# A graph network of four layers on one core: half of the first layer's V projection moved from the scatter loop into the stage of K and the key comparisons

## The chip, the cores and the metric

The kernel runs on one core of one Trainium2 chip. The metric is the device time of one execution in microseconds (us); the time before is the median of three runs.

## The reference, cut to what matters

Four graph layers follow each other on x (512 nodes, 512 features) with 16384 edges (`src`, `dst`, `edge_weight`); after each one comes a residual and a layer norm. Only the head of the first layer is touched by the change:

```python
bias = jnp.full((n, n), NEG)
bias = bias.at[diag, diag].set(0.0)
bias = bias.at[dst, src].set(edge_weight)        # the last edge of a pair of nodes wins
qkv = x @ Wqkv.T + bqkv
q, k, v = jnp.split(qkv, 3, axis=-1)             # 8 heads of 64
scores = einsum('hnd,hmd->hnm', q, k) / sqrt(64)
attn = softmax(scores + bias[None], axis=-1)
out = einsum('hnm,hmd->hnd', attn, v)
...
```

The later layers use the number of edges from each node to each other node (x summed over the edges), so the kernel builds two 512 x 512 matrices from the edge list: the counts and the edge weights.

## The kernel before, in words

Everything is float32 but the one-hot matrices of the edges, which are bfloat16. 512 is cut into `NB` = 4 blocks of 128. Each engine has its own program written out by hand, and the engines wait for each other by semaphores. TensorE writes into eight PSUM banks: four named `banks` and four named `ring`. The ring's order is a list (`ring_order`), which gives each product a position (`POS`) and says who empties it; `ring_banks` gives each product its bank. A product's first matmul waits until the one before it in its bank has been copied out (`claim`).

The start of the kernel has these stages:

- **Q** (`QT`, L1321): four products of four matmuls, between transposes of the edge codes.
- **K with the key comparisons** (L1372 and `compare`, L1361 and L1365): four products `KT` of four matmuls (passes) each. After every pass stand two comparisons, 32 in all. A comparison puts two banks full of distances between edge keys, and VectorE reduces each with one maximum (L938), which finds out whether a later edge has the same pair of nodes. Comparison p waits until VectorE has reduced comparison p - 2 (`pair_taken`). Beside it ScalarE and GpSimd make one-hot matrices (`early_hots`, L622, L624, L479).
- **The scatter loop**: 16 chunks of four groups. A group (`group`, L1399 and L1402) is two bfloat16 matmuls for counts and two float32 matmuls for weights in bank q. ScalarE copies the counts out (L652), GpSimd adds them into `A_SD` (L475), VectorE clears and folds the weights into `W_SD` (L964, L971), and makes the one-hot matrices for chunk c + 2 (L920, L927, and from chunk 12 on L859 as well) in between. Group g waits until VectorE has folded group g - 4 (`group_folded`). In the middle of chunks 0 to 12 TensorE also makes two score tiles (`beside`, L1385), which ScalarE copies out into `probs` (L592).
- **V** (`value_pass`, L1409): x @ Wv is made of 16 passes, 4 for each of 4 blocks. One pass stands behind each of chunks 0 to 11, and the last four behind chunk 15. ScalarE copies a finished block to `VB`, GpSimd adds its bias after the loop (L508).
- **The first attention**: `BD` turns `W_SD` (it waits for `bias_built`, which VectorE gives at the end of the loop), VectorE takes the row minima (L1028), ScalarE the exponentials (L686), TensorE turns the probabilities (L1289) and multiplies them with `VB` (L1462).

Of the kernel before, what the change touches and what calls it, by code (L numbers as in the profile page):

```python
# [15 lines left out]
NB = N // P  # L16
# [8 lines left out]
NI = NG // GI  # L25
# [6 lines left out]
AHEAD = 3  # L32
# [3 lines left out]
R = 4  # L36
# [2 lines left out]
STAT_SLOTS = 4  # L39

UNIT_HEADS = [0, 2, 1, 3, 4, 6, 5, 7]
LATER_TURNED = {1: 2, 2: 3}
INSIDE = [[("K", 1), ("Q", 0)], [("K", 2), ("Q", 1)], [("K", 3), ("V", 0)], [("Q", 2), ("Q", 3), ("V", 1)],
          [("V", 2)], [("V", 3)], [], []]
# [8 lines left out]
def beside_scatter():  # L53

    return [[("S", 2 * (c // NB), c % NB), ("S", 2 * (c // NB) + 1, c % NB)] for c in range(NI)]


def ring_order():
    order = []

    def add(stage, index, engine):
        order.append(((stage,) + tuple(index), engine))

    for b in range(NB):
        add("QT", (b,), "A")
    for b in range(NB):
        add("KT", (b,), "A")
    for c, names in enumerate(beside_scatter()):
        for name in names:
            add(name[0], name[1:], "A")  # L70
        for b in range(NB):
            if c == min(b * NB + NB - 1 + AHEAD, NI - 1):
                add("V", (b,), "A")
    for b in range(NB):
        add("BD", (b,), "AD"[b % 2])
    for h in range(H):
        for b in range(NB):
            add("PT", (h, b), "AD"[b % 2])
        if 2 <= h < 2 + NB:
            add("AD", (h - 2,), "D")  # L80
    for b in range(NB):
        add("OT", (b,), "A")
    for b in range(NB):
        add("WO", (b,), "D")
    for b in range(NB + 1):
        if b < NB:
            add("HT", (b,), "A")
        if b:
            add("W1", (b - 1,), "D")
    for b in range(NB + 1):  # L90
        if b:
            add("BETA", (b - 1,), "A")
        if b < NB:
            add("X1T", (b,), "A")
        if b:
            add("ALPHA", (b - 1,), "D")
    for b in range(NB):
        add("SUM", (b,), "D")
    for b in range(NB // 2):
        add("X2T", (b,), "A")  # L100
    add("KT2", (0,), "A")
    for b in range(NB):
        add("QT2", (b,), "A")
        if b in LATER_TURNED:
            add("X2T", (LATER_TURNED[b],), "A")
    for u in range(NU):
        for p in range(H // 2):
            add("ST", (u, p), "D")
    for b in range(NB // 2, NB):
        add("WO2", (b,), "D")  # L110
    for b in range(NB // 2, NB):
        add("HT2", (b,), "A")
    for f in range(2 * NB):
        add("FT", (f,), "A")
    for b in range(NB):
        add("FF", (b,), "D")
    for b in range(NB + 1):
        if b < NB:
            add("X3T", (b,), "A")
        if b:  # L120
            add("Z1", (b - 1,), "D")
    for b in range(NB):
        add("NST", (b,), "A")
    for b in range(NB):
        add("Z2", (b,), "D")
    return order
# [10 lines left out]
def ring_banks():  # L137
    claims = [name for name, _ in ORDER]
    for b in range(NB):
        claims.remove(("V", b))  # L140
        claims.insert(claims.index(beside_scatter()[b * NB + AHEAD][0]), ("V", b))
    bank_at, before, last_in, turn, held = {}, {}, {}, 0, None
    for name in claims:
        if name[0] == "S":
            turn += turn % R == held
        elif name[0] != "V":
            turn = POS[name] - (POS[("ST", 0, 0)] if POS[name] >= POS[("ST", 0, 0)] else 0)
        bank_at[name] = turn % R
        held = turn % R if name[0] == "V" else held if name[0] == "S" else None
        before[name] = last_in.get(turn % R)  # L150
        last_in[turn % R] = name
        turn += 1
    return bank_at, before
# [8 lines left out]
def gnn_program(nc, a, out):  # L162

    ctx = ExitStack()
    with ctx:
# [13 lines left out]
        VB = sb("VB", [P, NB, D])  # L179
# [183 lines left out]
        def bank_of(name):  # L363
            return ring[RING_BANK[name]]
# [209 lines left out]
        def _(act):  # L574
# [13 lines left out]
            def evac(name, dst, bias=None, scale=1.0, func=ACT.Identity, src=None):  # L588
                wait_full(act, name)
                src = bank_of(name)[:, :] if src is None else src(bank_of(name))  # L590
                if bias is None:
                    ins = act.activation(dst, src, ACT.Copy, scale=scale)  # L592
                else:
                    ins = act.activation(dst, src, func, bias=bias, scale=scale)
                ins.then_inc(act_emptied, 1)
# [30 lines left out]
            for c in range(2, EARLY):  # L626
                early_hots(c)
                if c % 3 == 1:
                    evac(("KT", c // 3 - 1), KB[:, c // 3 - 1, :], bias=col[:, 1, c // 3 - 1:c // 3])
            evac(("KT", NB - 1), KB[:, NB - 1, :], bias=col[:, 1, NB - 1:NB])  # L630

            def widen(slot_, hot_, ready, lap):

# [9 lines left out]
                evac(name, probs[:, k, :])  # L643

            def take_value(c):
                if c >= 0 and c % NB == NB - 1:
                    evac(("V", c // NB), VB[:, c // NB, :])

            def take_counts(g, q):
                act.wait_ge(group_full, g + 1)  # L650
# [623 lines left out]
        def _(pe):  # L1274
# [77 lines left out]
            def compare(p):  # L1352
# [13 lines left out]
                                            rows_r[part, e + P:e + 2 * P], start=True, stop=True)  # L1366
                last.then_inc(pair_full, 1)

            for b in range(NB):
                t = claim(("KT", b))  # L1370
                for k in range(NB):
                    last = nc.tensor.matmul(t[:, :], cols(WA[:, 1, :, :], k, b), XT[:, k, :], start=(k == 0),  # L1372
                                            stop=(k == NB - 1))
                    if k == NB - 1:
                        last.then_inc(ring_full, 1)
                    for p in range(2):
                        compare((b * NB + k) * 2 + p)
            pe.wait_ge(loads["wv0"], 16)
            wait_emptied(pe, ("KT", NB - 1))

            def beside(c):
# [22 lines left out]
                last.then_inc(group_full, 1)  # L1404

            def value_pass(c):
                b, k = c // NB, c % NB
                t = claim(("V", b)) if k == 0 else bank_of(("V", b))
                last = nc.tensor.matmul(t[:, :], cols(XT, k, b), WA[:, 2, k, :], start=(k == 0), stop=(k == NB - 1))  # L1409
                if k == NB - 1:  # L1410
                    last.then_inc(ring_full, 1)

            for c in range(AHEAD):
                beside(c)
# [1 line left out]
            with pe.If(wide < 1):  # L1416
                for c in range(NI):
                    pe.wait_ge(*src_hot_at(c))
                    for q in range(GI):
                        hots(c + 1, c * GI + q + 1)  # L1420
                        group(c * GI + q, q, c % 2, src_hot_of(c))
                        if q == 1 and c + AHEAD < NI:
                            beside(c + AHEAD)
                    if c < NI - NB:
                        value_pass(c)
                for c in range(NI - NB, NI):
                    value_pass(c)
            with pe.Else():
                for c in range(NI):
# [275 lines left out]
```

## Time and profile before

| | |
|---|---|
| time, three runs | 486.81, 492.05, 492.12 us, median 492.05 us |
| the profiled execution | 487.07 us, its span 485.3 us |
| TensorE busy | 454.4 us (94%), mean granted clock 0.989 |
| VectorE busy | 310.7 us (64%) |
| ScalarE, GpSimd busy | 190.5 us (39%), 140.9 us (29%) |
| K and the key comparisons | 28.16 to 56.83 us of the span |
| scatter loop on TensorE | 60.62 to 137.9 us, the last four V passes to 141.35 us |

The span is the part of the execution that the profile covers; 1.8 us of the profiled execution lie outside it. In the rows below, PE is TensorE's matmuls, PEld its weight loads, DVE VectorE, ACT ScalarE, POOL GpSimd and SP SyncE; L12 is a line of the kernel; the granted clock is given as a share of the full one. A pass is recorded as two matmuls ("x2").

### The profile page before, as it was taken

The numbers are of one execution on the slowest core, as the hardware profiler recorded it, in microseconds if no ns is written. First come the engines' busy times: TensorE is split into PE (matmuls) and PEld (weight loads), VectorE is DVE, ScalarE is ACT, GpSimd is POOL, SyncE is SP. The second block draws the span as 40 slices with busy tenths as digits, with TensorE's granted clock in tenths as the row PEclk, the third lists the DMA queues.
The fourth block names the chain that finished last, engine by engine and source line by source line (L and its number), as shares of the span: only waits on it lengthen the run. The fifth ranks groups of instructions, "written<-read, shape, count | busy, mean of one in ns | idle before, by whom it ended". The sixth has DMA issues, their size and how long they took to land.

```text
span 485.3 us, 7060 instructions
## 1 busy us (share of the span) xinstructions
PE 454.4 (94%) x2281; PEld 283.6 (58%) x2281; DVE 310.7 (64%) x648; ACT 190.5 (39%) x377; POOL 140.9 (29%) x155
## 2 busy tenths in 40 slices
PE   5999999999688999999999999999999999999995
PEld 2532366665567999444444888656754886444442
DVE  7789989898959778469405237848996300664015
ACT  3489566755439772222110353514231331011010
POOL 4099144433461008100001717454600620000000
PEclk9999999999888999999999999999999999999999
DMA  7800000000027005165400000002004000000002
GB/s 256 303 0 0 1 3 1 2 2 1 2 90 259 1 2 186 75 248 187 130 21 0 1 1 0 0 1 88 0 2 173 1 1 0 1 0 0 0 1 86
DMA packets 13602, 25.82 MB, mean 53 GB/s; under 512 B 896, under 2 KB 1280, under 8 KB 13568
## 3 DMA queue, kind: packets, MB, share of 16 engines
q1 hardware_dynamic: 13568, 25.38, 14.9%
q8 instruction: 20, 0.33, 0.3%
q14 instruction: 14, 0.11, 0.1%
HBM read 24.33 MB, written 1.05 MB: 52 GB/s over the span
## 4 chain that ended last, share of the span: by engine, by line
PE 79%; DVE 12%; ACT 3%; issue 2%; POOL 1%; DVEq 1%; DMA 0%; POOLq 0%; SPq 0%; ACTq 0%
PE ring L1283 30%; PE banks L1462 6%; PE banks L1402 5%; PE ring L1289 4%; DVE HH L938 3%; PE banks L1564 3%; PE banks L1555 3%; PE ring L1596 3%; PE banks L1596 3%; PE ring L1580 3%; PE banks L1520 2%; PE ring L1321 2%; PE ring L1409 2%; PE ring L1385 2%; PE ring L1372 2%
## 5 line engine op out<-in xcount | busy, mean ns | idle before, releaser
L1283 PE MATMUL ring<-G,WA 128*128 128x512 f32 x160 | 70.3, 594 | 1.5 <-ACT WA L592 0.9
L1283 PEld LDWEIGHTS ring<-G,WA 128*128 128x128 f32 x160 | 29.8, 190 | 36.8 <-issue 35.4
L475 POOL TENSOR_TENSOR A_SD<-A_SD,HH 128x128 f32 x64 | 32.5, 508 | 56.3 <-ACT HH L652 48.3
L1402 PE MATMUL banks<-RB,WB 128*128 128x128 f32 x256 | 45.4, 303 | 0.0
L606 ACT ACTIVATE sd<-mv,eps 128x1 f32<-128x1 f32 x32 | 9.4, 294 | 82.4 <-DVE mv L1088 82.4
L511 POOL TENSOR_TENSOR RB<-X,vec 128x512 f32<-128x512 f32 x8 | 10.0, 1273 | 99.8 <-DVE X L1110 72.2
L1114 DVE TENSOR_TENSOR HH<-ring,RB 128x512 f32<-128x512 f32 x10 | 6.9, 692 | 48.6 <-PE ring L1283 48.6
L1402 PEld LDWEIGHTS banks<-RB,WB 128*128 128x128 f32 x256 | 37.1, 206 | 0.0
L1228 DVE TENSOR_REDUCE G<-ring 128x256 f32<-128x2048 f32 x8 | 18.3, 2292 | 27.9 <-PE ring L1580 27.9
L592 ACT ACTIVATE WA<-ring 128x512 f32<-128x512 f32 x40 | 23.1, 591 | 30.6 <-PE ring L1289 30.6
L938 DVE TENSOR_REDUCE HH<-banks 128x6 f32<-128x768 f32 x32 | 28.4, 951 | 1.7 <-PE banks L1365 1.4
L1462 PE MATMUL banks<-VB,WA 128*128 128x64 f32 x256 | 29.4, 274 | 0.0
L1462 PEld LDWEIGHTS banks<-VB,WA 128*128 128x128 f32 x256 | 29.1, 192 | 0.0
L652 ACT ACTIVATE HH<-banks 128x128 f32<-128x128 f32 x64 | 17.6, 279 | 24.0 <-PE banks L1402 22.8
L927 DVE TENSOR_TENSOR RB<-X,HH 128x256 f32<-128x256 bf16 x56 | 26.5, 473 | 0.0
L686 ACT ACTIVATE G<-G,nmax 128x512 f32<-128x512 f32 x32 | 22.9, 716 | 5.8 <-DVE nmax L1028 5.7
L557 POOL TENSOR_TENSOR G<-G 128x1024 f32<-128x1024 f32 x7 | 16.4, 2349 | 29.5 <-DVE G L1245 16.7
L1118 DVE SCALAR_TENSOR_TENSOR HH<-ring,rc,RB 128x512 f32<-128x512 f32 x8 | 6.0, 751 | 29.3 <-PE ring L1283 29.3
L1028 DVE CUSTOM_DVE_ANT_0 G<-G,WA 128x512 f32<-128x512 f32 x32 | 22.2, 732 | 1.9 <-ACT WA L592 1.8
L1114 DVE TENSOR_TENSOR RB<-ring,vec 128x512 f32<-128x512 f32 x8 | 5.5, 690 | 26.3 <-PE ring L1283 26.3
L1283 PE MATMUL ring<-WB,WA 128*128 128x512 f32 x48 | 21.0, 594 | 0.7 <-ACT WA L767 0.7
L920 DVE TENSOR_TENSOR X<-iota,HH 128x256 bf16<-128x256 bf16 x56 | 18.6, 331 | 4.8 <-issue 4.8
(208 smaller groups left out, 944.5 us busy)
## 6 DMA issues: line engine op xcount, KB each, us to landing
WA<-in_wqkv SPq DMA_DIRECT2D x2, 1024.0 KB, 8.7
WB<-in_wo SPq DMA_DIRECT2D x2, 1024.0 KB, 8.0
WC<-in_w SPq DMA_DIRECT2D x2, 1024.0 KB, 7.7
G<-in_w SPq DMA_DIRECT2D x1, 2048.0 KB, 13.0
G<-in_w SPq DMA_DIRECT2D x2, 1024.0 KB, 6.9
WA<-in_xT SPq DMA_DIRECT2D x4, 256.0 KB, 4.1
WA<-in_wqkv SPq DMA_DIRECT2D x4, 256.0 KB, 4.6
vec<-in_g SPq DMA_DIRECT2D x4, 256.0 KB, 8.1
```

The source lines that it names most:

```text
L475: pool.tensor_tensor(win, win, cnt_g[:, q, :, :], ALU.add).then_inc(group_added, 1)
L592: ins = act.activation(dst, src, ACT.Copy, scale=scale)
L686: act.activation(probs[:, k, :], probs[:, k, :], ACT.Exp, bias=nmax[:, k:k + 1], scale=-1.0, accum_out=row_sums[:, k:k + 1]).then_inc(exp_ ...
L920: dve.tensor_tensor(dst_hot[:, c % 2, q, :, :], iota_2[:, :, :], keys.rearrange("p (n j) -> p n j", n=1).broadcast_to([P, P, 2]), ALU.is_e ...
L927: dve.tensor_tensor(weight_hot[:, c % 2, q, :, :], dst_hot[:, c % 2, q, :, :], weights.rearrange("p (n j) -> p n j", n=1).broadcast_to([P, ...
L938: dve.tensor_reduce(later_of[:, 2 * (p % 2):2 * (p % 2) + 2, p // 2, :], bank_all[:, p % 2 * 2:p % 2 * 2 + 2, 0:3 * P].rearrange("p r (c e ...
L1028: dve.tensor_tensor_reduce(out=probs[:, k, :], in0=probs[:, k, :], in1=B_DS[:, b, :], scale=-1.0, scalar=3.0e38, op0=ALU.add, op1=ALU.min, ...
L1283: last = nc.tensor.matmul(t[:, :], lhs(k), rhs_(k), start=(k == 0), stop=(k == n_k - 1))
L1289: last = nc.tensor.transpose(t[:, k * P:(k + 1) * P], block_of(k), ident[:, :])
L1402: last = nc.tensor.matmul(weights, src_wide[:, slot_, q, :, j], weight_hot[:, slot_, q, :, j], start=False, stop=(j == 1), skip_group_chec ...
L1462: last = nc.tensor.matmul(bank[b][:, g * HD:(g + 1) * HD], probsT[g % 2][:, m, b * P:(b + 1) * P], VB[:, m, g * HD:(g + 1) * HD], start=(m ...
L1596: last = nc.tensor.matmul(t, cols(w1, k, f % NB), XT[:, k, half * UN:(half + 1) * UN], start=(k == 0), stop=(k == NB - 1))
```

## The change

Blocks 0 and 1 of V are made between the passes of K: behind the second and the fourth pass of each K product (and their comparisons) stands one pass of V, eight in all. Blocks 2 and 3 stay in the scatter loop: their passes stand behind chunks 1, 3, 5, 7 and 9, 11, 13, 14. The other chunks have none, and none is left behind chunk 15. The wait for the V weights (`wv0`) moves ahead of the first pass of V. ScalarE copies block 0 out between the early one-hots (at c = 7) and block 1 behind the last K product. The ring's order and its banks follow.

```diff
+LATER_VALUES = {2: [1, 3, 5, 7], 3: [9, 11, 13, 14]}
...
     for b in range(NB):
         add("KT", (b,), "A")
+        if b % 2:
+            add("V", (b // 2,), "A")
...
                 if c % 3 == 1:
                     evac(("KT", c // 3 - 1), KB[:, c // 3 - 1, :], bias=col[:, 1, c // 3 - 1:c // 3])
+                if c == 7:
+                    evac(("V", 0), VB[:, 0, :])
             evac(("KT", NB - 1), KB[:, NB - 1, :], bias=col[:, 1, NB - 1:NB])
+            evac(("V", 1), VB[:, 1, :])
...
             def take_value(c):
-                if c >= 0 and c % NB == NB - 1:
-                    evac(("V", c // NB), VB[:, c // NB, :])
+                for b, at in LATER_VALUES.items():
+                    if c == max(at):
+                        evac(("V", b), VB[:, b, :])
...
+            def value_part(b, k):
+                t = claim(("V", b)) if k == 0 else bank_of(("V", b))
+                last = nc.tensor.matmul(t[:, :], cols(XT, k, b), WA[:, 2, k, :], start=(k == 0), stop=(k == NB - 1))
+                if k == NB - 1:
+                    last.then_inc(ring_full, 1)
+
             for b in range(NB):
                 t = claim(("KT", b))
                 for k in range(NB):
...
                     for p in range(2):
                         compare((b * NB + k) * 2 + p)
-            pe.wait_ge(loads["wv0"], 16)
+                    if b == 0 and k == 0:
+                        pe.wait_ge(loads["wv0"], 16)
+                    if k % 2:
+                        value_part(b // 2, b % 2 * 2 + k // 2)
             wait_emptied(pe, ("KT", NB - 1))
...
             def value_pass(c):
-                b, k = c // NB, c % NB
-                t = claim(("V", b)) if k == 0 else bank_of(("V", b))
-                last = nc.tensor.matmul(t[:, :], cols(XT, k, b), WA[:, 2, k, :], start=(k == 0), stop=(k == NB - 1))
-                if k == NB - 1:
-                    last.then_inc(ring_full, 1)
+                for b, at in LATER_VALUES.items():
+                    if c in at:
+                        value_part(b, at.index(c))
...
                         if q == 1 and c + AHEAD < NI:
                             beside(c + AHEAD)
-                    if c < NI - NB:
-                        value_pass(c)
-                for c in range(NI - NB, NI):
                     value_pass(c)
```

## Rows read from the trace of the kernel before

**Rows 1.** Chain that ended last, in the comparison stage: start, length, engine, output, line

```profile
31.71 1.05 PE ring L1372 x2
...
33.08 1.84 DVE HH L938 x2
34.96 0.28 PE banks L1361 x2
...
35.30 1.05 PE ring L1372 x2
```

**Rows 2.** Waits, 28 to 60.6 us: who waited for whom, total us, times, longest

```profile
ACT KB L594 <- PE ring L1372: 4.8, 2, 4.4
...
PE banks L1361 <- DVE HH L938: 1.9, 8, 0.5
```

**Rows 3.** The same chain in the first scatter chunk: one V pass

```profile
64.51 0.86 PE ring L1409 x2
```

**Rows 4.** Windows of chunks 2, 13, 14: length, busy PE, PEld, DVE, ACT, POOL, PEclk, DMA

```profile
69.79:74.38 4.59, 4.59 (x32) 3.10 (x31) 4.32 (x18) 2.92 (x7) 2.12 (x4) 1.00 0.02 5
...
123.07:128.59 5.52, 3.21 (x25) 2.56 (x26) 5.11 (x18) 2.82 (x9) 2.29 (x4) 1.00 0.02 3
128.59:134.25 5.66, 4.43 (x24) 3.93 (x25) 4.82 (x17) 1.90 (x5) 2.14 (x4) 0.58 0.00 1
```

**Rows 5.** Groups by line, 60.6 to 97.4 us: clears on DVE, count copies on ACT

```profile
L652 ACT ACTIVATE HH<-banks 128x128 f32<-128x128 f32 x32 | 8.9, 279 | 11.3 <-PE banks L1402 10.5
...
L964 DVE SCALAR_TENSOR_TENSOR W_SD<-banks,W_SD 128x128 f32 x30 | 8.6, 287 | 1.1 <-ACT HH L652 0.8
```

**Rows 6.** VectorE's timeline: first clear of chunks 2, 3, 9, 10, 14; one L859

```profile
71.83 0.28 DVE L964 SCALAR_TENSOR_TENSOR W_SD<-banks,W_SD 128x128 f32 x1
...
76.43 0.28 DVE L964 SCALAR_TENSOR_TENSOR W_SD<-banks,W_SD 128x128 f32 x1
...
105.93 0.29 DVE L964 SCALAR_TENSOR_TENSOR W_SD<-banks,W_SD 128x128 f32 x1
...
111.22 0.29 DVE L964 SCALAR_TENSOR_TENSOR W_SD<-banks,W_SD 128x128 f32 x1
...
115.52 0.69 DVE L859 TENSOR_TENSOR X<-iota,HH 128x1024 bf16<-128x1024 bf16 x1
...
133.26 0.29 DVE L964 SCALAR_TENSOR_TENSOR W_SD<-banks,W_SD 128x128 f32 x1
```

**Rows 7.** Waits, 60 to 141 us (the scatter loop)

```profile
PE banks L1399 <- DVE W_SD L971: 5.4, 10, 1.3
DVE X L920 <- issue: 4.8, 14, 0.4
DVE W_SD L964 <- ACT HH L652: 1.8, 5, 0.5
```

**Rows 8.** Timelines of VectorE and of GpSimd, 101 to 103 us

```profile
101.21 0.28 DVE L920 TENSOR_TENSOR X<-iota,HH 128x256 bf16<-128x256 bf16 x1
...
102.34 0.55 DVE L920 TENSOR_TENSOR X<-iota,HH 128x256 bf16<-128x256 bf16 x1
...
102.29 0.45 POOL L475 TENSOR_TENSOR A_SD<-A_SD,HH 128x128 f32 x1 [0.36 <-ACT HH L652]
```

**Rows 9.** Timelines of TensorE and of VectorE at the end of the loop

```profile
137.91 3.59 PE L1409 MATMUL ring<-WA 128*128 128x512 f32 x8
...
140.66 0.29 DVE L971 TENSOR_TENSOR W_SD<-W_SD,banks 128x128 f32 x1
142.79 0.87 DVE L1028 CUSTOM_DVE_ANT_0 G<-G,WA 128x512 f32<-128x512 f32 x1 [1.84 <-ACT WA L592]
```

**Rows 10.** Windows elsewhere, columns as in rows 4

```profile
10.00:15.00 5.00, 3.87 (x24) 1.95 (x23) 4.69 (x18) 2.56 (x4) 0.00 (x0) 1.00 1.04 393
25.00:30.00 5.00, 5.00 (x20) 1.94 (x18) 3.55 (x4) 3.69 (x5) 4.77 (x3) 1.00 0.00 0
...
144.00:146.00 2.00, 0.66 (x4) 0.42 (x4) 1.97 (x6) 1.14 (x3) 0.79 (x1) 1.00 0.99 371
```

More of the change, by code:

```diff
@@ L70, in ring_order @@
             add(name[0], name[1:], "A")
-        for b in range(NB):
-            if c == min(b * NB + NB - 1 + AHEAD, NI - 1):
+        for b in range(NB // 2, NB):
+            if c == min(max(LATER_VALUES[b]) + AHEAD, NI - 1):
                 add("V", (b,), "A")
@@ L140, in ring_banks @@
         claims.remove(("V", b))
-        claims.insert(claims.index(beside_scatter()[b * NB + AHEAD][0]), ("V", b))
+        if b in LATER_VALUES:
+            claims.insert(claims.index(beside_scatter()[LATER_VALUES[b][0] + AHEAD][0]), ("V", b))
+        else:
+            claims.insert(claims.index(("KT", 2 * b)) + 1, ("V", b))
     bank_at, before, last_in, turn, held = {}, {}, {}, 0, None
@@ L145, in ring_banks @@
             turn += turn % R == held
-        elif name[0] != "V":
+        elif name[0] == "V":
+            held = turn % R if name[1] in LATER_VALUES else None
+        elif name[0] != "KT":
             turn = POS[name] - (POS[("ST", 0, 0)] if POS[name] >= POS[("ST", 0, 0)] else 0)
         bank_at[name] = turn % R
-        held = turn % R if name[0] == "V" else held if name[0] == "S" else None
+        if name[0] not in ("V", "S"):
+            held = None
         before[name] = last_in.get(turn % R)
```

## Prediction

> **What bounds the kernel now.** I read the chain of waits first, then the windows chunk by chunk, then the timelines of VectorE and TensorE side by side, and last the waits. The change touches two stages, and each has to be read by itself; that TensorE is busy for most of the span says nothing about either.
>
> In the comparison stage the chain repeats one pattern eight times. From the K pass at 31.71 to that at 35.30 [rows 1] is one cycle of 3.59 us: a K pass on TensorE (1.05), the first comparison behind it, two reductions on VectorE (1.84), and the last comparison of the next pass, which could not start before the reductions were through. The reader is to see that a cycle holds two K passes and only one is on the chain. It is the even one (k = 0, 2). The odd one lies beside VectorE's two reductions. TensorE's idle time in the whole stage is 1.9 us [rows 2], so the stage is nearly balanced: VectorE's reductions fill it, and TensorE has hardly any room.
>
> In the scatter loop the chain runs through TensorE up to 98 us, with a V pass of 0.86 us in each chunk [rows 3], and a window of chunk 2 shows TensorE busy for 4.59 of 4.59 us [rows 4]. That invites the reading that TensorE sets the pace. The count of instructions speaks against it: up to 97.4 us ScalarE has copied the counts of 32 groups, VectorE has only started the clear of 30 [rows 5]. VectorE is behind and falls further behind. It had its input long before it used it, so a chain that steps from VectorE to ScalarE there follows a release that came at the same moment and was not needed. VectorE's clears start at 71.83 in chunk 2 and at 105.93 in chunk 9 [rows 6]: 34.10 us for seven chunks, 4.87 each, against 4.59 that TensorE needs. What VectorE waits for in the whole loop is 1.8 us on ScalarE, five times, at the loop's two ends, and 4.8 us that are its own loads of a window word [rows 7]. TensorE, once its lead of four groups is used up, waits for the folds: 5.4 us [rows 7]. So VectorE paces the loop from about the first chunk to the last, and its own length is its own work.
>
> **The change part by part.** The sum is made against the profiled execution (487.07 us, span 485.3); that lies 5.0 us under the median of 492.05, near the fastest run. I carry the difference over to the median.
>
> Eight V passes in the comparison stage: each stands behind the comparisons of an odd pass, so between the comparison at 34.96 and the K pass at 35.30 [rows 1]. That is on the chain, not beside the reductions. The next comparison and so the next two reductions start later by the whole pass, 0.86 us [rows 3]. Eight times 0.86 is +6.9 us. The eighth stands behind the last comparison, where VectorE's reductions and weight one-hots run on, but TensorE's six score tiles come next and the first group behind these, and they were already nearly as late as VectorE; I count it in full. Lower bound: all of TensorE's 1.9 us of waiting [rows 2] is absorbed, 5.0. Upper bound: a pass costs what a K pass costs here, 1.05 [rows 1], 8.4.
>
> The Trainium skill bears on that last difference. A K pass between comparisons takes 1.05 us where a V pass between scatter groups takes 0.86 [rows 1, 3]. The page TensorEngine Tiling (Array Packing), under Key Properties, says that a change of tiling mode drains the engine, and comparisons use 32 rows where passes use 128. By that rule a V pass next to a K pass brings no new change of mode, and the sum is 6.9; were each pass to pay its own, it would be 8.4.
>
> The wait for the V weights: DMA is idle from 25 to 30 us [rows 10], so they are there, 0. It stands in front of the second K pass, and what is queued behind it is the whole stage.
>
> ScalarE's copies of blocks 0 and 1: two instructions, moved out of the loop. ScalarE will wait at c = 7 for the later K and V products, and the one-hots of chunks 8 to 11 queue behind that wait. Before, it had 4.4 us to spare in front of the last K copy [rows 2], and these one-hots are needed only from chunk 8 on, so 0. The score tile that falls into block 1's bank needs its copy, which follows the V pass by less than the two tiles ahead of it take: 0, at most 0.6.
>
> Passes gone from the scatter loop: chunks 0, 2, 4, 6, 8, 10 lose one, 13 and 14 gain one. TensorE's chunk falls from 4.59 to 3.73 us, VectorE's work does not change, and VectorE paces. Directly 0. TensorE will be held in step by the folds from early on, not from chunk 8. What can change is how GpSimd's additions fall on VectorE's instructions: an L920 took 0.28 us by itself and 0.55 while GpSimd added [rows 8]. For chunks in step there are rows to go by: from 105.93 to 133.26 are five chunks with four L859 of 0.61 each (0.69 less the overlap) [rows 6], (27.33 - 2.44) / 5 = 4.98 us; out of step they took 4.87. Seven chunks (1 to 7) would then go from 4.87 to 4.98, +0.8. Bounds: the fastest chunk took 4.60 and the slowest 5.29 [rows 6]. Over thirteen chunks with a mean of 4.91 that is -4.0 to +4.9; I take +0.8, as it comes from the same condition, TensorE in step.
>
> The four passes behind chunk 15: TensorE made them from 137.91 on, while VectorE folded until 140.95 [rows 9]. They held up `BD` by 0.4 us at most, and the copy of block 3 stood on ScalarE ahead of the first `BD` copy. The first row minimum at 142.79 can come 0.5 us earlier. In their place TensorE stands idle for 3 us ahead of `BD`, which may cost clock: I take -0.3, between -0.5 and +2.5 (a lower clock from `BD` until the product with V, an estimate of half of the 5 us of matmuls there). V passes behind chunks 13 and 14 lie where TensorE has 2.3 us idle in a chunk [rows 4]: 0, up to 0.7 if the clock is low. GpSimd's bias additions to V come behind the count additions as before, ahead of their use: 0. No DMA and no SyncE instruction moves.
>
> Sum: 6.9 + 0.8 - 0.3 = +7.4 us. 485.3 + 7.4 = 492.7 span, 494.5 time; with the median's 5.0 us, 499.5. That is 1.5% slower, and about 2% is what a measurement of this kernel can tell from no change.
>
> **The rivals.**
>
> TensorE paces the loop after all, as the chain has it up to 98 us. Then chunks 0, 2, 4 and 6 give back 0.86 each, -3.4, and the comparison stage still costs 6.9: 492.05 + 6.9 - 3.4 - 0.3 = 495.2. For it: the full windows of TensorE [rows 4]. Against it: rows 5 and 7. Chance 0.12.
>
> The passes are hidden in the comparison stage, which means that the chain there is wrong, and the loop and its tail give back 3.4 + 3.4: 485.2. Against it are the 1.9 us of idle time in that stage [rows 2]. Chance 0.04; with all one-hot conflicts gone as well, 481, faster by over 2%: 0.02.
>
> Slower by over 2%: the clock. Place: the chunks without a V pass. TensorE is busy there for 3.73 of 4.98 us, 75%. If that lets the granted clock fall to the lower level of 1.2 GHz, such a chunk needs up to twice 3.73, 7.5 us (an estimate by doubling), against 4.98 on VectorE: about 2.5 us a chunk, less a lead of some 1 us. Six such chunks add 9: 508. It decides when busy shares near 75% are no longer enough. For it: chunk 13 was busy for 3.21 of 5.52 us, 58%, and the clock fell behind it to 0.58 in the mean [rows 4]. Against it: 3.87 of 5.00 us, 77%, ran at 1.00 [rows 10], and neighbouring chunks have a V pass and are at 92%. The page TensorE: Matmul & The Clock Gate, under What's actually happening, says the chip grants the clock by how busy TensorE has lately been; that speaks for this rival, and the trace agrees as far as chunk 13 goes. Chance 0.13. The same end is reached by the forecast's own mechanism with slow chunks throughout (+4.9 in place of +0.8): 0.05.
>
> The change does not do what it says: a bank handed on late in the ring holds up K or the score tiles, and the comparison stage grows by more than the passes. By the order of banks each has been copied out before. At most 0.6 more: 500. Chance 0.03.
>
> **How the numbers follow.** Forecast 0.61, at 499.5 with bounds of its own from 491 to 502. Faster by over 2% is 0.02. Slower by over 2% (beyond 501.9) is 0.13 + 0.05 = 0.18. The rest, 0.80, is within 2%. For eight in ten, the low end reaches past the rival at 495.2 and allows for a median at the level of the fastest run, 491; the high end is 504, past the slow chunks, short of the clock.
>
> **What the profile would show.** The cycle of the comparison stage at 4.45 us in place of 3.59, with V passes on the chain and VectorE idle by 0.86 at each; first group at 67.4 in place of 60.62; VectorE's reductions still 0.9 each. VectorE without waits in the loop, 4.9 to 5.0 us a chunk, from the first clear of chunk 2 to the last fold as long as before (69.1 us) to within 2; TensorE waiting for folds from chunk 1 or 2 on. Granted clock 1.00 up to chunk 12. First row minimum near 150. I am wrong if VectorE's loop gets shorter by over 3 us (something in TensorE's pace did hold it), if the comparison stage grows by under 5 us, or if the clock falls in the loop.

## The result, and the profile after

| | before | changed |
|---|---|---|
| time, median of six runs | 487.58 us (486.81 to 492.12) | 495.56 us (493.49 to 497.09) |
| profiled execution, its span | 487.07, 485.3 us | 497.09, 495.3 us |
| mean granted clock | 0.989 | 0.988 |

The ratio is 1.015, with a 95% interval of 1.0114 to 1.0187: the change makes the kernel slower by 1.5%. The forecast was 499.5 us and +1.5% (+7.4 us). Three more runs of the kernel before brought its median down from 492.05 to 487.58, so the level was off; the difference (8.0 us between the medians) was near.

The two traces are best compared at five marks, each the first or last instruction of its kind (us of the span):

| mark | before | changed | later by | added since the mark before |
|---|---|---|---|---|
| first scatter group on TensorE | 60.62 | 68.07 | 7.45 | 7.45 |
| last fold starts on VectorE | 140.66 | 149.06 | 8.40 | 0.95 |
| first row minimum | 142.79 | 150.88 | 8.09 | -0.31 |
| first product with V | 152.48 | 162.49 | 10.01 | 1.92 |
| end of the span | 485.3 | 495.3 | 10.0 | 0.0 |

Everything behind the first product with V takes as long as before. The profiled execution is the longest of the changed kernel's six, 1.5 us above their median, so its 10.0 us are more than the 8.0 between the medians. The first three rows add up to 8.09; whether a usual execution of the changed kernel has the 1.92 of the fourth as well is not shown, as no trace of one was kept. Each stage below is told from the traces.

The chain that ended last in the comparison stage of the changed kernel, to be laid beside rows 1 (start, length, engine, output, line; L1384 is V's pass, L1391 K's, L951 the reduction):

```profile
31.73 1.06 PE ring L1384 x2
32.78 0.86 PE ring L1391 x2
33.64 0.23 PE banks L1374 x4
33.95 1.83 DVE HH L951 x2
35.83 0.28 PE banks L1374 x2
36.17 1.05 PE ring L1384 x2
```

The cycle is 36.17 - 31.73 = 4.44 us where it was 3.59 [rows 1], with V's pass on the chain in front of K's. The two together take 1.92; the K pass behind it is down from 1.05 to 0.86. In the waits of this stage (28 to 67.2 us: who waited for whom, total us, times, longest) VectorE waits for comparisons eight times, 7.7 us; before it did so once, 1.4 us. TensorE's own waiting has not been used up but has grown from 1.9 us [rows 2] to 4.2:

```profile
DVE HH L951 <- PE banks L1378: 7.7, 8, 1.5
...
PE banks L1374 <- DVE HH L951: 4.2, 8, 0.5
```

Both engines wait for each other in turn. Behind the last V pass the chain has 0.6 us that the forecast left out. It goes through ScalarE:

```profile
62.83 1.07 PE ring L1384 x2
...
63.92 0.48 ACT VB L601
...
65.73 0.59 ACT G L601
66.36 1.61 PE ring L1407 x3
```

ScalarE has to copy block 1 of V, then widen a one-hot matrix, and only then copies the first score tile; TensorE's fifth score tile (L1407) wants that tile's bank.

In the loop the waits of VectorE and TensorE (67 to 150 us) answer to rows 7. TensorE waits more for the folds (9.1 in place of 5.4 us), VectorE hardly more for ScalarE (3.2 in place of 1.8, of which 1.9 is the first clear, waiting for the late first group):

```profile
PE banks L1421 <- DVE W_SD L984: 9.1, 18, 1.6
...
DVE W_SD L977 <- ACT HH L665: 3.2, 5, 1.9
```

Windows of 5 us (length, busy PE, PEld, DVE, ACT, POOL, PEclk, DMA share, GB/s) show TensorE 72 to 97% busy between 80 and 130 us, with the granted clock at 1.00. Between 60 us and the product with V it is at the lower level, 1.2 GHz, only behind chunk 14 (from 142 us) and once more ahead of the product with V (156 to 162 us):

```profile
110.00:115.00 5.00, 4.29 (x29) 2.98 (x30) 4.58 (x17) 2.93 (x8) 1.90 (x5) 1.00 0.02 5
...
120.00:125.00 5.00, 3.58 (x25) 2.29 (x25) 4.55 (x16) 1.20 (x4) 1.39 (x4) 1.00 0.00 0
```

### The profile page after: what moved, and what is told of

The parts are those of the page before. It is cut to its first block, busy times and chain, and to the rows that moved or that the text cites. A ratio compares the mean times of both kernels' runs of the same rounds, so it can differ in the third digit from the quotient of the medians.

```text
span 495.3 us, 7060 instructions
## 1 busy us (share of the span) xinstructions
PE 454.9 (92%) x2281; PEld 283.0 (57%) x2281; DVE 312.2 (63%) x648; ACT 191.3 (39%) x377; POOL 140.8 (28%) x155
## 3 DMA queue, kind: packets, MB, share of 16 engines
HBM read 24.33 MB, written 1.05 MB: 51 GB/s over the span
## 4 chain that ended last, share of the span: by engine, by line
PE 74%; DVE 14%; issue 4%; ACT 3%; DVEq 2%; POOL 1%; DMA 0%; POOLq 0%; SPq 0%; ACTq 0%
PE ring L1296 29%; PE banks L1479 6%; PE ring L1302 5%; PE banks L1581 3%; DVE HH L951 3%; PE banks L1572 3%; PE ring L1613 3%; PE banks L1613 3%; PE ring L1597 3%; DVE W_SD L977 2%; DVE X L933 2%; PE ring L1384 2%; PE banks L1537 2%; PE ring L1334 2%; PE banks L1424 2%
## 5 line engine op out<-in xcount | busy, mean ns | idle before, releaser
L1424 PE MATMUL banks<-RB,WB 128*128 128x128 f32 x256 | 44.1, 296 | 0.0
L1424 PEld LDWEIGHTS banks<-RB,WB 128*128 128x128 f32 x256 | 35.6, 198 | 0.0
L951 DVE TENSOR_REDUCE HH<-banks 128x6 f32<-128x768 f32 x32 | 28.4, 951 | 7.7 <-PE banks L1378 7.7
L940 DVE TENSOR_TENSOR RB<-X,HH 128x256 f32<-128x256 bf16 x56 | 25.4, 454 | 0.0
L933 DVE TENSOR_TENSOR X<-iota,HH 128x256 bf16<-128x256 bf16 x56 | 20.0, 357 | 4.9 <-issue 4.9
L1302 PE MATMUL ring<-ident,G 128*128 128x128 f32 x128 | 18.9, 303 | 3.9 <-ACT G L699 3.8
L977 DVE SCALAR_TENSOR_TENSOR W_SD<-banks,W_SD 128x128 f32 x64 | 18.6, 290 | 5.7 <-ACT HH L665 3.2
```

Of the source, the lines that this page charges most:

```text
L933: dve.tensor_tensor(dst_hot[:, c % 2, q, :, :], iota_2[:, :, :], keys.rearrange("p (n j) -> p n j", n=1).broadcast_to([P, P, 2]), ALU.is_e ...
L940: dve.tensor_tensor(weight_hot[:, c % 2, q, :, :], dst_hot[:, c % 2, q, :, :], weights.rearrange("p (n j) -> p n j", n=1).broadcast_to([P, ...
L951: dve.tensor_reduce(later_of[:, 2 * (p % 2):2 * (p % 2) + 2, p // 2, :], bank_all[:, p % 2 * 2:p % 2 * 2 + 2, 0:3 * P].rearrange("p r (c e ...
L977: dve.scalar_tensor_tensor(out=win, in0=group_bank[q][:, 0, :, :], scalar=0.0, in1=win, op0=ALU.is_equal, op1=ALU.mult).then_inc(bias_clea ...
L1302: last = nc.tensor.transpose(t[:, k * P:(k + 1) * P], block_of(k), ident[:, :])
L1424: last = nc.tensor.matmul(weights, src_wide[:, slot_, q, :, j], weight_hot[:, slot_, q, :, j], start=False, stop=(j == 1), skip_group_chec ...
```

## The experiments

Each is an edit of the kernel before or of the changed kernel, timed beside runs of the kernel before. Marks as in the table above; they and the span are of one profiled execution, the ratio is of all timed ones:

| run | first group | first group to last fold | to row minimum | to product with V | span | ratio of times to before |
|---|---|---|---|---|---|---|
| before | 60.62 | 80.04 | 2.13 | 9.69 | 485.3 | 1 |
| changed | 68.07 | 80.99 | 1.82 | 11.61 | 495.3 | 1.015 |
| v_one_block | 64.03 | 80.04 | 2.28 | 9.54 | 488.7 | 1.008 (1.006 to 1.0101) |
| v_after_even | 67.09 | 80.73 | 1.82 | 9.96 | 492.4 | 1.0169 (1.0141 to 1.0196) |
| v_between_pair | 64.43 | 80.75 | 2.02 | 9.77 | 489.7 | 1.0128 (1.0101 to 1.0155) |
| v_all_behind | 60.61 | 81.90 | 12.43 | 10.67 | 502.7 | 1.0265 (1.0244 to 1.0286) |
| counts_thin | 60.64 | 76.30 | 2.35 | 9.50 | 481.6 | 0.9915 (0.9884 to 0.9946) |
| v_tail_inside | 60.62 | 79.80 | 1.82 | 10.50 | 485.5 | 1.001 (0.999 to 1.003) |
| v_tail_bias | 60.60 | 79.81 | 1.89 | 9.50 | 484.6 | 0.9986 (0.9962 to 1.0009) |
| v_twice | 60.64 | 85.38 | 2.19 | 10.42 | 491.7 | 1.0109 (1.0062 to 1.0157) |
| after_again | 68.03 | 81.09 | 1.82 | 11.49 | 495.2 | 1.016 (1.0115 to 1.0205) |
| bias_early | 68.04 | 81.01 | 1.82 | 9.79 | 493.6 | 1.0142 (1.0098 to 1.0186) |
| counts_bf16 | 60.60 | 78.81 | 1.82 | 9.79 | 484.2 | 0.9914 (0.9881 to 0.9948) |

**v_one_block**: one block in the comparison stage.

```diff
-LATER_VALUES = {2: [1, 3, 5, 7], 3: [9, 11, 13, 14]}
+LATER_VALUES = {1: [0, 1, 2, 3], 2: [4, 5, 6, 7], 3: [8, 9, 10, 11]}
...
-                    if k % 2:
+                    if k % 2 and b < 2:
                         value_part(b // 2, b % 2 * 2 + k // 2)
```

(The ring's order and ScalarE's copies follow.)

> The changed kernel with only block 0 of V between the K passes (four passes, in its first half); blocks 1 to 3 stand one pass behind each of chunks 0 to 11, none behind chunk 15. Theory A (each pass in the comparison stage lies on its chain, the scatter loop is paced by VectorE and returns nothing): first scatter group 3.4 us later than before (near 64.1 us), loop as long as before within 1 us, time 3 to 4 us above before (about +0.7%). Theory B (what costs is the first group's start behind ScalarE, or the bank order, and not the passes): the comparison stage grows by the same 6.8 us as with eight passes or by nothing. Theory C (the emptier chunks 0, 2, 4, 6 of the changed kernel gave some of it back): this one loses as much as the changed kernel, since its chunks 0 to 11 are full again.

Four passes, four times 0.86: the first group starts at 64.03, 3.41 us later than before. It waits for VectorE there, not for ScalarE (the bracket names who ended the wait of 0.36 us):

```profile
64.03 0.27 PE L1420 MATMUL banks<-X,G 128*128 128x128 bf16 x2 [0.36 <-DVE RB L926]
```

The loop has the length of before to 0.01 us. 490.54 us against 487.05 is +3.5. So a pass costs its full length in this stage (theory A), and theories B and C are out.

**v_after_even**: the passes behind the even K passes.

```diff
-                    if k % 2:
+                    if k % 2 == 0:
                         value_part(b // 2, b % 2 * 2 + k // 2)
```

(ScalarE's copies and the ring's order follow: each block of V comes out ahead of the K product beside it.)

> The changed kernel with its eight passes behind the even passes of K (k = 0, 2) in place of the odd ones. Theory A1 (a cycle of two K passes holds one K pass, two comparisons and two reductions one after the other, whichever pass it is, so that the V pass lengthens the cycle wherever it stands between a comparison pair and a K pass; only which K pass lies on the chain changes): cycle 4.4 us as in the changed kernel, first group 0.5 to 1 us earlier as no V pass stands behind the last comparison (67.0 to 67.6 us), time 0.5 to 1 us under the changed kernel. Theory A2 (my prediction's reading, that the gap behind an even pass lies beside VectorE's two reductions and has 0.4 us of room): cycle 4.05 us, first group near 64.5 us, time 3 us under the changed kernel.

TensorE's timeline (start, length; the bracket is idle time and who ended it) from one late comparison to the next:

```profile
33.56 0.28 PE L1374 MATMUL banks<-G 32*128 32x256 bf16 x2 [0.53 <-DVE HH L951]
33.68 0.22 PE L1378 MATMUL banks<-G 32*128 32x128 bf16 x2
33.82 1.12 PE L1384 MATMUL ring<-WA 128*128 128x512 f32 x2
34.79 1.02 PE L1391 MATMUL ring<-WA 128*128 128x512 f32 x2
...
38.00 0.28 PE L1374 MATMUL banks<-G 32*128 32x256 bf16 x2 [0.53 <-DVE HH L951]
```

4.44 us a cycle again, as A1 has it. What the chain shows in rows 1 as "the even pass is on the chain, the odd one is beside the reductions" is not a property of the places. A long gap between comparisons makes that gap the one on the chain, and the other slides under the reductions. The first group is 1.0 us earlier than in the changed kernel, where it waited for TensorE's score tiles; here it waits for VectorE, as no V pass and no late copy stand behind the last comparison.

**v_between_pair**: the V pass between the two comparisons of an odd pass.

```diff
-                    for p in range(2):
-                        compare((b * NB + k) * 2 + p)
+                    compare((b * NB + k) * 2)
...
                     if k % 2:
                         value_part(b // 2, b % 2 * 2 + k // 2)
+                    compare((b * NB + k) * 2 + 1)
```

> The changed kernel with each of the eight passes between the two comparisons of an odd pass, in place of behind them. By the same count of steps (a K pass, a comparison and two reductions in a row) VectorE then reduces the first of the pair while TensorE makes the V pass: cycle 4.25 us or a little less in place of 4.44, which is about TensorE's own work (two K passes of 1.06, one V pass of 1.06 as it changes tiling as well, four comparisons of 0.27); first group near 66 us, time 1.5 to 2 us under the changed kernel. If TensorE's pass time alone decided (0.86 more in any place) it would be the changed kernel's time, and the first group near 68.

```profile
29.38 1.12 PE L1391 MATMUL ring<-WA 128*128 128x512 f32 x2
30.50 0.28 PE L1374 MATMUL banks<-G 32*128 32x256 bf16 x2
...
30.76 1.12 PE L1384 MATMUL ring<-WA 128*128 128x512 f32 x2
31.82 0.28 PE L1374 MATMUL banks<-G 32*128 32x256 bf16 x2
...
33.48 1.13 PE L1391 MATMUL ring<-WA 128*128 128x512 f32 x2
...
37.53 1.12 PE L1391 MATMUL ring<-WA 128*128 128x512 f32 x2
```

From the odd K pass at 33.48 to the next at 37.53 are 4.05 us, and TensorE's timeline has no idle time in it. The same eight passes cost 0.46 us each here (4.05 - 3.59) and not 0.86, though TensorE works longer on them: now V's pass takes 1.06 as well, from 30.76 to 31.82. The page TensorEngine Tiling (Array Packing) of the Trainium skill, under Key Properties, says a change of tiling mode drains the engine. The traces agree: a pass between comparisons takes 1.05, one behind another pass 0.86. I expected a cycle of 4.25 and the first group near 66; it starts at 64.43. The eighth pass ends ahead of the last comparison, so ScalarE's copy is no longer late either. The median is 492.6 us, 3 us under that of the changed kernel. The two were not timed side by side and the intervals of their ratios overlap; in the traces the first group is 3.64 us earlier.

**v_all_behind**: no V pass in the loop at all.

```diff
-                    if c < NI - NB:
-                        value_pass(c)
-                for c in range(NI - NB, NI):
+                for c in range(NI):
                     value_pass(c)
```

(The ring's order and banks and ScalarE's copies follow.)

> The kernel before with all 16 V passes behind chunk 15, so that no chunk has one. VectorE paces the loop: from the first group to VectorE's last fold 80.3 us as before, within 1.5 us (GpSimd's additions fall differently), and the 12 passes more behind the loop cost 12 x 0.86 = 10.3 us, time about +10 us. TensorE paces the loop up to 98 us (as the chain of waits has it): chunks 0 to 7 take 3.73 in place of 4.59, the loop is 7 us shorter or more, time +3 us. If the granted clock falls in chunks with TensorE at 75% busy, it shows here in chunks 0 to 11, and the loop is longer by 2 us or more for each such chunk.

```profile
85.00:90.00 5.00, 4.19 (x30) 2.84 (x28) 4.59 (x17) 3.03 (x7) 1.84 (x5) 1.00 0.01 3
```

TensorE is down to 84% busy and the loop is not 7 us shorter but 1.9 us longer, a little outside my 1.5. That ends the reading by which TensorE paces the loop. VectorE's chunks 2 to 8 take 5.0 to 5.2 us against 4.6 to 5.4 before. The clock stays at 1.00 in these chunks, so the rival of a falling clock has no place there. The time is 12.5 us over the kernel before: 10.3 from the twelve passes more behind the loop, 1.9 from the loop. (The span of 502.7 is of the slowest execution, at 504.54 us; the median is 499.56.)

**v_twice**: each V pass behind chunks 0 to 11 made twice.

```diff
-                last = nc.tensor.matmul(..., start=(k == 0), stop=(k == NB - 1))
+                if c < NI - NB:
+                    nc.tensor.matmul(t[:, :], cols(XT, k, b), WA[:, 2, k, :], start=(k == 0), stop=False)
+                last = nc.tensor.matmul(..., start=(k == 0 and c >= NI - NB), stop=(k == NB - 1))
```

> The kernel before with each V pass behind chunks 0 to 11 made twice (blocks 0 to 2 of V come out doubled). TensorE then needs 4.59 + 0.86 = 5.45 us a chunk. VectorE paced the loop before at 4.87 us: twelve chunks grow by 0.58 each, +7 us. TensorE paced it: +0.86 each, +10.3 us.

The other side of the same question. TensorE needs 5.45 us a chunk and now paces; this is how that looks in the waits:

```profile
DVE W_SD L964 <- ACT HH L652: 7.1, 22, 0.5
```

22 waits of VectorE for ScalarE's counts in place of five [rows 7]. The loop is 5.3 us longer, under both figures expected, and far from 10.3. Chunks 9 to 12 took 5.3 to 5.6 us before, so there was next to nothing to add in them, which the expectation had not seen; the nine in front of these grew by 5.0 us, from 43.95 to 48.98.

**counts_thin**: GpSimd adds 1 of 32 columns of each window of counts.

```diff
-                pool.tensor_tensor(win, win, cnt_g[:, q, :, :], ALU.add)
+                pool.tensor_tensor(win[:, :, 0:1], win[:, :, 0:1], cnt_g[:, q, :, 0:1], ALU.add)
```

> The kernel before with GpSimd's count additions cut to 1 of 32 columns of a window (the counts are wrong from here on, and start at one in place of zero so that all stays finite). If GpSimd's additions slow VectorE's instructions with two inputs in SBUF (0.55 in place of 0.28 us) and VectorE paces the loop: VectorE's chunk falls from 4.87 towards 4.5 us, until TensorE's own 4.59 us holds it in chunks 0 to 11; the loop from first group to last fold is 3 to 4 us shorter than 80.0, time -3 to -4 us. If the slow chunks have another cause: loop and time as before.

By line, 60 to 134 us (busy us, mean ns), first the kernel before, then this one:

```profile
L927 DVE TENSOR_TENSOR RB<-X,HH 128x256 f32<-128x256 bf16 x56 | 26.5, 473 | 0.0
L920 DVE TENSOR_TENSOR X<-iota,HH 128x256 bf16<-128x256 bf16 x56 | 18.6, 331 | 4.8 <-issue 4.8
L964 DVE SCALAR_TENSOR_TENSOR W_SD<-banks,W_SD 128x128 f32 x57 | 16.4, 288 | 1.7 <-ACT HH L652 0.8 <-issue 0.3
```

```profile
L927 DVE TENSOR_TENSOR RB<-X,HH 128x256 f32<-128x256 bf16 x56 | 23.7, 423 | 0.0
L964 DVE SCALAR_TENSOR_TENSOR W_SD<-banks,W_SD 128x128 f32 x61 | 17.8, 291 | 3.7 <-ACT HH L652 1.3 <-DVE W_SD L971 1.0 <-issue 0.4
...
L920 DVE TENSOR_TENSOR X<-iota,HH 128x256 bf16<-128x256 bf16 x56 | 15.9, 284 | 5.1 <-issue 5.1
```

The two instructions with both inputs in SBUF get faster, by 50 and 47 ns; the clear, with one input in PSUM, does not. The loop is 3.7 us shorter and the time 3.7 us less. Chunks 1 to 8 take 4.57 to 4.77 us, about TensorE's 4.59. So VectorE paced the loop, and GpSimd's additions were why it was slower than TensorE. The GPSIMD Engine Reference of the Trainium skill, under Specifications, has GpSimd's SBUF interfaces shared with VectorE and names instructions with two SBUF inputs; these rows agree.

**v_tail_inside**: the kernel before, with its last four V passes behind chunks 12, 13, 14 and 14.

```diff
-                    if c < NI - NB:
+                    if c < NI - 1:
                         value_pass(c)
-                for c in range(NI - NB, NI):
-                    value_pass(c)
+                    if c == NI - 2:
+                        value_pass(NI - 1)
```

(ScalarE's copy of block 3 moves with them.)

> The kernel before with its last four V passes behind chunks 12, 13, 14, 14 (TensorE waits for VectorE there) in place of behind chunk 15. Nothing in the comparison stage changes. If VectorE paces, the loop stays at 80.0 us to its last fold, and the first row minimum comes 0.3 to 0.5 us after it earlier than before (1.7 in place of 2.1 us behind the last fold's start); time -0.3 to -0.5 us, hardly to be told from before. If idle time of TensorE ahead of the turning of W_SD costs clock, the stage from the row minimum to the first product with V is longer than 9.7 us by 0.5 to 2, and the time is the same as before or worse.

The row minimum comes 0.3 us sooner behind the last fold, and the stage after it is 0.8 longer (the first row minimum took 1.68 us, beside GpSimd's additions of V's bias); the time is that of before (487.72 us). Taking TensorE's passes from behind the loop is worth nothing by itself.

**v_tail_bias**: that, and V's bias added to blocks 0 to 2 ahead of the counts of chunk 15.

```diff
-                with pool.Fori(0, NI) as i:
+                with pool.Fori(0, NI - 1) as i:
...
+                add_bias(range(NB - 1))
+                for q in range(GI):
...
+                    add_counts((NI - 1) * GI + q, q, base)
+                add_bias([NB - 1])
```

> As v_tail_inside, and GpSimd adds V's bias to blocks 0 to 2 ahead of the counts of chunk 15 (there VectorE's instructions have one input in PSUM and GpSimd has room) in place of behind them. If the bias additions slow the first row minima (0.87 and 1.03 us in place of 0.69), this gives another 0.5 us: time -0.8 to -1.0 us against before. If the row minima are slow for another reason, or the counts of chunk 15 now come too late, the same time as v_tail_inside.

The first three row minima take 1.02, 0.69 and 0.69 us where v_tail_inside has 1.68, 1.03 and 0.68, and the stage is 1.0 us shorter (9.50 against 10.50). 486.39 us, 1.3 less than v_tail_inside; against before the interval includes no difference.

**after_again**: the changed kernel once more.

> The changed kernel unaltered, for a second trace of it. Its first trace has 11.6 us from the first row minimum to the first product with V, where the kernel before has 9.7; the granted clock was 0.50 from 156 to 162 us of the span. If that belongs to the change (TensorE idle ahead of the turning of W_SD, V's bias additions later on GpSimd), this trace has 11 us or more again. If it is where the clock happened to fall in that execution, it has 9.6 to 10.5 us, and the span is 1 to 2 us under 495.3. The comparison stage (first group at 68.07) and the loop (81.0 us) come out the same to 0.1 us either way.

11.49 us from the row minimum to the product with V, 11.61 in the first trace, so the stage is not long by one accident. Both traces also have the clock near 0.50 from 142 to 144 us, and both are of the longest of their timed executions (497.09 and 496.98 us, medians 495.56 and 496.18). v_after_even and v_between_pair have the same scatter loop; in their traces the clock was low at V's pass behind chunk 13 and back at 1.00 at that behind chunk 14, and the stage took 9.96 and 9.77. So these two traces do not show that the length belongs to the change whatever the clock does.

**bias_early**: the changed kernel, and GpSimd adds the bias to blocks 0 and 1 ahead of the loop.

```diff
             pool.engine_nop().then_inc(group_added, GI)
+            pool.wait_ge(loads["bv0"], 16)
+            for b in range(2):
+                wait_emptied(pool, ("V", b))
+                pool.tensor_tensor(VB[:, b, :], VB[:, b, :], vec[:, slot["bv0"], :], ALU.add).then_inc(values_ready, 1)
...
-            for b in range(NB):
+            for b in range(2, NB):
```

> The changed kernel, and GpSimd adds V's bias to blocks 0 and 1 ahead of the loop, where it is idle, in place of behind it. If the bias additions slow VectorE's first row minima (in the changed kernel the third took 1.75 us, the fourth 0.69), the stage from the first row minimum to the first product with V is shorter by 1.0 to 1.5 us and the time by about as much, 494.5 us where the changed kernel has 495.6. If the clock alone made the stage long: no difference beyond where the clock falls.

The first three row minima of the changed kernel, and of this one, on VectorE's timeline:

```profile
150.88 1.11 DVE L1041 CUSTOM_DVE_ANT_0 G<-G,WA 128x512 f32<-128x512 f32 x1 [1.53 <-ACT WA L601]
152.63 1.03 DVE L1041 CUSTOM_DVE_ANT_0 G<-G,WA 128x512 f32<-128x512 f32 x1
153.59 1.75 DVE L1041 CUSTOM_DVE_ANT_0 G<-G,WA 128x512 f32<-128x512 f32 x1
```

```profile
150.87 0.69 DVE L1044 CUSTOM_DVE_ANT_0 G<-G,WA 128x512 f32<-128x512 f32 x1 [1.53 <-ACT WA L604]
152.21 0.69 DVE L1044 CUSTOM_DVE_ANT_0 G<-G,WA 128x512 f32<-128x512 f32 x1
152.82 0.69 DVE L1044 CUSTOM_DVE_ANT_0 G<-G,WA 128x512 f32<-128x512 f32 x1
```

3.89 us against 2.07: 1.82 us, and the stage is 1.7 us shorter, 9.79 in place of 11.49, though the clock was at 0.50 in part of it here too. But the two traces differ in more than the edit. Windows of 2 us at the end of chunk 14 (columns as above), first the changed kernel, then this one:

```profile
140.00:142.00 2.00, 0.49 (x5) 0.53 (x6) 1.96 (x6) 0.81 (x1) 0.56 (x1) 1.00 0.00 0
142.00:144.00 2.00, 2.00 (x6) 0.79 (x5) 1.21 (x5) 0.69 (x3) 0.90 (x2) 0.52 0.00 0
```

```profile
140.00:142.00 2.00, 0.50 (x5) 0.53 (x6) 1.96 (x6) 0.80 (x1) 0.54 (x1) 1.00 0.00 0
142.00:144.00 2.00, 2.00 (x15) 1.41 (x14) 1.21 (x5) 1.38 (x5) 0.92 (x2) 1.00 0.00 0
```

TensorE had done the same until 142 us; then the clock fell in the changed kernel and not here. So V's pass behind chunk 14 did not take longer here, and GpSimd's additions of chunk 15's counts started 1.1 us sooner. Part of the 1.8 us is that, and not the moved additions: in v_after_even and v_between_pair, whose counts were on time with all four bias additions behind them, the same three row minima took 2.85 and 2.66 us (1.14, 1.03, 0.68 and 0.95, 1.03, 0.68). By these rows, as an estimate, 0.6 to 0.8 us are the moved additions and the other 1.0 to 1.2 the late counts. That fits the timed gain, 0.9 us against the run beside it (496.18) and 0.3 against the changed kernel's first (495.56), within the intervals of both.

**counts_bf16**: v_tail_bias, with the counts handed to GpSimd as bfloat16.

```diff
-        cnt_g = hf[:, 256:768].rearrange("p (q b n) -> p q b n", q=GI, b=NB)
+        cnt_g = hf[:, 256:512].bitcast(BF16).rearrange("p (q b n) -> p q b n", q=GI, b=NB)
```

> As v_tail_bias, and ScalarE writes the counts of a group for GpSimd as bfloat16 (small whole numbers, so nothing is lost) in place of float32. If what blocks VectorE is the bytes that GpSimd reads, its additions fall under 0.45 us and the loop gets 1 to 2 us shorter than 79.8; time 1 to 2 us under v_tail_bias, and so under both kernels. If it is the time of an addition, which goes by elements: additions of 0.45 to 0.46 us, loop and time as v_tail_bias (486.4 us).

By line, first v_tail_bias, then this kernel:

```profile
L475 POOL TENSOR_TENSOR A_SD<-A_SD,HH 128x128 f32 x58 | 30.0, 518 | 52.9 <-ACT HH L661 46.1 <-POOL A_SD L475 6.7
...
L932 DVE TENSOR_TENSOR X<-iota,HH 128x256 bf16<-128x256 bf16 x56 | 18.5, 331 | 4.8 <-issue 4.8
```

```profile
L475 POOL TENSOR_TENSOR A_SD<-A_SD,HH 128x128 bf16 x60 | 28.5, 476 | 54.1 <-ACT HH L661 42.3 <-POOL A_SD L475 11.8
...
L932 DVE TENSOR_TENSOR X<-iota,HH 128x256 bf16<-128x256 bf16 x56 | 16.8, 300 | 4.4 <-issue 4.4
```

GpSimd's addition is down from 518 to 476 ns in the mean (the shortest from 452 to 422), VectorE's L932 from 331 to 300, and the loop from 79.8 to 78.8 us. 484.12 us: faster than the kernel before by 0.9%, and the one version here with all of the work in it whose interval lies below the kernel before. How much of it is the shorter addition and how much another alignment of the two engines, these rows do not tell.

## Why the prediction was right, and where a step was off

The sum was +7.4 us, the measured ratio 1.015 is +7.3 on 487.6, the medians are 8.0 apart, and the profiled pair shows +10.0. The mechanism was right for the two stages that the change touches; the stage behind them was wrong in the trace. Step by step, against the traces:

- **Eight passes on the chain of the comparison stage, +6.9.** Right. The cycle is 4.44 where 4.45 was forecast, and v_one_block shows the cost per pass, 3.41 / 4 = 0.85. The reading behind it was half right. I took the place behind an odd pass for the costly one; v_after_even shows the other to cost the same, and v_between_pair shows the place that costs half.
- **The score tile that waits for block 1's copy, "0, at most 0.6".** It was the upper end: 0.6, as the first group came at 68.07 and not 67.4 (67.5 by the forecast's own 60.62 + 6.9). I compared the copy with two score tiles and left out the 1.06 us of widening that ScalarE does behind the copy and ahead of the first score tile.
- **VectorE paces the loop; the loop returns nothing, +0.8.** Right, +0.95. Counting instructions on both sides of a supposed wait was the argument that held; the chain alone pointed to TensorE. v_all_behind, v_twice and counts_thin show it from three sides.
- **No passes behind chunk 15, -0.3, and the clock ahead of the product with V.** To the row minimum it was right, -0.31. The forecast put a low clock there into its upper bound only. From the fourth row minimum to the product with V the trace has 6.51 us where it was 5.88: 0.6 us of the 1.92. The chain ran before through 8 of TensorE's turning matmuls (1.27 us) at a granted clock of 1.00; here it runs through 16 (3.83 us) with the clock at 0.50 almost to their end. Six of the thirteen traces have the clock low up to the product with V (changed, after_again, bias_early, v_all_behind, v_twice, counts_bf16), and in all six this stretch takes 6.4 to 6.5 us; in the other seven it takes 5.9.
- **GpSimd's bias additions "as before, ahead of their use: 0", and V's pass behind chunk 14, "0, up to 0.7 if the clock is low".** This step failed in the profiled execution. The additions are ahead of their use, but not as before. V's pass behind chunk 14 met the low clock and took 1.71 us on the chain (below), so the counts of chunk 15 came later, and with them GpSimd's additions of V's bias, which run beside VectorE's first row minima. They began 0.12 us before the last fold; before the change, 1.27 us before it. From the first row minimum to the fourth are 5.10 us here and 3.81 before: 1.3 us of the 1.92. Against bias_early, whose first three take 0.69 each, the additions cost 1.8 us here and 0.5 before. I allowed the low clock for VectorE's folds alone and did not follow it to GpSimd. In v_after_even and v_between_pair, where the clock fell one chunk sooner, this step held. The chain of the changed kernel at the end of the loop, and GpSimd's timeline there and, last, in the kernel before:

```profile
141.51 0.28 PE banks L1421 x2
141.78 0.62 PE banks L1424 x4
142.40 1.71 PE ring L1384 x2
```

```profile
148.94 5.85 POOL L517 TENSOR_TENSOR VB<-VB,vec 128x512 f32<-128x512 f32 x4
```

```profile
139.39 5.40 POOL L508 TENSOR_TENSOR VB<-VB,vec 128x512 f32<-128x512 f32 x4
```

- **The clock in chunks without a V pass** did not fall: 1.00 at 86% and at 72% busy.
- **The level.** I added 5.0 us for the median of three runs, two of which stood at 492 us. The three runs after them stood at 487 to 488, and that is why 499.5 was 4 us high. What makes an execution of the kernel before take 5 us more is not shown.

That the sum came close to the 8.0 between the medians is no luck of terms that cancel: to the first row minimum the traces add up to 8.09, and 0.6 of the 0.7 us that the forecast lacks there is ScalarE's late copy. What stays open: whether a usual execution has the longer stage ahead of the product with V, where the clock falls from one execution to the next, and why the loop's chunks differ by 0.3 to 0.5 us between arrangements, which was only put down to GpSimd's timing.

## What to carry to other kernels

Work moved off a busy engine gains nothing where another engine sets the pace; before trusting a chain that steps to an engine, count how many items each side has done, and a producer that is two items ahead was not waited for. Where two engines hand work to and fro through two buffers, the place inside a pair can matter more than which pair: here an insertion cost its full length beside either hand-over and about half between the two comparisons of a pair, where TensorE had no idle time left. Of a step on one engine follow what it delays on all others, including work that is "off the path" but slows the engine that paces, as GpSimd's additions did. And before a cost is read off two traces, see whether they differ in more than the edit: a clock that fell in one and not in the other made, by the estimate above, more than half of what bias_early seemed to gain.

## What the runs showed of the hardware

- A 128-row pass of 512 columns took 0.86 us behind another such pass and 1.05 between comparisons that use 32 rows, so that two passes side by side are cheaper for TensorE than two apart, and were still slower for the kernel (4.44 against 4.05 us a cycle).
- VectorE's row minimum of 128x512, two inputs in SBUF, took 0.69 us alone and up to 1.75 beside GpSimd's additions of 128x512; a clear with one input in PSUM took 0.29 with or without GpSimd.
- TensorE's granted clock stayed at 1.00 in the changed kernel's loop while it was 86% and 72% busy. It was at 0.52 from 142 to 144 us, after TensorE had worked for 0.49 us of the two before; in bias_early it stayed at 1.00 there, after 0.50 us of work in the same two.
